# Attention with low-rank FFN on eight cores: probabilities turned by DMA, FFN moved between the scores and the weighted sum

## The chip, the cores and the metric

The kernel runs on the 8 cores of one Trainium2 chip, every core on its own share of the rows. A core has a matrix engine (TensorE, PE in the profile, with PEld for its weight loads), VectorE (DVE), ScalarE (ACT), GpSimd (POOL) and SyncE (SP). Here SP does nothing but issue DMAs, one after another in program order, and POOL issues the DMAs that convert from 32-bit to bf16, besides one small power operation per norm. The metric is the device time of one execution in microseconds, that of the slowest core.

## The reference

```python
x = _layernorm(x + attn(x))            # causal attention, 4 batches of 8192 rows of 1024
x = _layernorm(x + ffn(x))
# attn: q, k, v = x Wq, x Wk, x Wv; softmax(mask(q k^T) / 32) v Wo      (all 1024 wide)
# ffn:  gelu((x U1) V1 + b1) U2 V2 + b2        (1024 -> 256 -> 4096 -> 256 -> 1024)
```

## The kernel before, in words

Weights are folded first: M = Wq Wk^T / 32 and W = Wv Wo, so the scores are (x M) x^T and the attention's output is ((P x) W) divided by the row sum. Two cores share a batch; each owns half of the 128-row blocks. A core's 4096 rows are worked on in 8 groups (g = 0 to 7) of 512 rows. Group g looks at 2g + 2 chunks of 512 keys: 2g whole ones and the two on the diagonal, of which a 128-row block j needs only 128 (j + 1) columns.

For one group the matrix engine does, in this order: z = (x M) of the group (8 tiles of 512 columns, `z_tile`), the scores S = z x^T chunk by chunk (`score_tiles`, 4 tiles a chunk), the turning of the probabilities by multiplying with the identity (`turn_tile`, four 128x128 blocks a tile), the weighted sum O = x^T P^T (`values_chunk`, 8 tiles e, each summed over all chunks), the product with W (8 tiles, "wo"), then the rows after the first norm turned in the same way ("xt"), and the FFN: "p1" (x U1), 32 rounds of `hidden` and `down`, and the last product "f" with V2. Group g + 1's z and its first score chunk stand between pieces of group g's FFN part: z after wo, the first score chunk after the FFN rounds and before f.

The softmax is done with one maximum per tile: DVE takes the row maximum of a score tile (`row_max`), ACT the exponential with the row sum (`exps`), and once a row block has all its tiles, ACT computes factors against the group's maximum (`fac`), by which DVE multiplies the probabilities (`rescale`). Then a tile is turned on PE into PSUM, and ACT and DVE copy it back in place.

PSUM has 8 banks of 512 columns: 6 in a ring that all tiles pass through in turn, and 2 for accumulation (the 8 tiles e of O two at a time, and the FFN's 256-wide sum q2). A tile's claim waits until the bank's previous tile has been copied out. Order is written out by hand on every engine; semaphores connect them.

x comes from HBM as bf16 copies, xtb (keys along the free axis, 8 KB rows) and xnb (rows of 2 KB), which POOL's converting DMAs write (`cast_xt`, `cast_xn`: 1 MB and 2 MB of result). In group g POOL issues those of group g + 2, right behind the first norm's power operations. SP loads 1 MB chunks into a ring of 5 slots (`load_scores`, `load_values`); each load waits for the last use of its slot. One chunk of group 1 (keys of chunk 1) is read back from xtb to a place of its own, "c1", and waits there for the FFN's sum of group 0.

Of the kernel before, what the change touches and what calls it, by code (L numbers as in the profile page):

```python
# [15 lines left out]
NG = 8  # L16
RB = 6
SLOTS = 5

# [11 lines left out]
def turn_order(g):  # L31

    n = 2 * g + 2
    first = [(c, j) for c in range(2) for j in range(3)] + [(c, 3) for c in range(2)]
    return first + [(c, j) for c in range(2, n) for j in range(4)]


def n_units(g):
    return (g + 4) // 4


def psum_numbers():


    ring, ring_out, acc, acc_out, count = {}, [], {}, [], {}

    def put(number, out, key, by):
        count[by] = count.get(by, 0) + 1
        number[key] = len(out)
        out.append((by, count[by]))  # L50

    def product(name, h, n_ring):
        for e in range(8):
            put(ring if e < n_ring else acc, ring_out if e < n_ring else acc_out, (name, h, e),
                name + ("_act" if e % 2 == 0 else "_dve"))

    def z(g, f):
        put(ring, ring_out, ("z", g, f), "z")

    def scores(g, ts):  # L60
        for t in ts:
            for j in range(4):
                put(ring, ring_out, ("s", g, t, j), "exp")

    def turned_x(g, c):
        for j in range(4):
            for h in range(2):
                put(ring, ring_out, ("xp", g, c, j, h), "xp_act" if h == 0 else "xp_dve")
# [4 lines left out]
    for f in range(6):  # L73
        z(0, f)
    turned_x(0, 1)
    for f in range(6, 8):
        z(0, f)
    scores(0, range(2))
    product("w", 0, 8)
    for g in range(NG):  # L80
        if g > 0:
            scores(g, range(1, 2 * g + 2))
        for c, j in turn_order(g):
            put(ring, ring_out, ("t", g, c, j), "turn_dve" if j % 2 == 0 else "turn_act")
        for e in range(8):
            put(acc, acc_out, ("av", g, e), "ot_act" if e % 2 == 0 else "ot_dve")
        if g == 0:
            product("w", 1, 8)
            turned_x(1, 0)
        for j in range(4):  # L90
            for h in range(2):
                put(ring, ring_out, ("wo", g, j, h), "x1")
        if g == 0:
            turned_x(1, 1)
        if g + 1 < NG:
            for f in range(6):
                z(g + 1, f)
        for j in range(4):
            for h in range(2):
                put(ring, ring_out, ("xt", g, j, h), "xt")  # L100
        if g + 1 < NG:
            z(g + 1, 6)
        for rc in range(2):
            put(ring, ring_out, ("p1", g, rc), "p1")
        if g + 1 < NG:
            z(g + 1, 7)
        for rc in range(2):
            put(acc, acc_out, ("q2", g, rc), "q2")
        for fc in range(32):
            put(ring, ring_out, ("h", g, fc), "gelu")  # L110
        if g + 1 < NG:
            scores(g + 1, range(1))
        for j in range(4):
            for h in range(2):
                put(ring, ring_out, ("f", g, j, h), "r2")
    return ring, ring_out, acc, acc_out


RING, RING_OUT, ACC, ACC_OUT = psum_numbers()
# [6 lines left out]
def stream_numbers():  # L126
# [4 lines left out]
    used = [("full", RING[("s", 1, 2, 3)] + 1)] + [("acc", ACC[("av", 1, 7)] + 1)] * 4  # L131
    for g in range(2, NG):
        for t, c in enumerate(score_chunks(g)):
            number[("s", g, t)] = len(used)
            used.append(("full", RING[("s", g, t, 3)] + 1))
        nu = n_units(g)
        order = [(e, u) for u in range(nu) for e in range(2)]
        order += [(e, u) for e in range(2, 8) for u in range(nu)]
        for e, u in order:
            number[("v", g, e, u)] = len(used)  # L140
            if u == nu - 1:
                used.append(("acc", ACC[("av", g, e)] + 1))
# [4 lines left out]


STREAM, USED = stream_numbers()


# [24 lines left out]
def build_program():  # L176
    nc = bass.Bass("TRN2", target_bir_lowering=False)

    xt_d = nc.dram_tensor("xt", [16, 128, 4096], F32, kind="ExternalInput")
    xn_d = nc.dram_tensor("xn", [8, 8, 128, 1024], F32, kind="ExternalInput")  # L180
# [17 lines left out]
    xnb = nc.dram_tensor("xnb", [8, 8, 128, 1024], BF16, kind="Internal")  # L198
    mscr = nc.dram_tensor("mscr", [128, 8192], BF16, kind="Internal")

    ctx = contextlib.ExitStack()
    with ctx:
        E = ctx.enter_context
        P = E(nc.sbuf_tensor("p_sb", [128, 32768], BF16))
# [5 lines left out]
        zt = E(nc.sbuf_tensor("zt", [128, 4096], BF16))  # L210
        ot = E(nc.sbuf_tensor("ot", [128, 4096], BF16))
        x1 = E(nc.sbuf_tensor("x1", [128, 4096], F32))
        q2_sb = E(nc.sbuf_tensor("q2_sb", [128, 1024], BF16))
# [24 lines left out]
        m_sb = P[:, 24576:32768]  # L238
        x16 = P[:, 0:4096]
        x1t = P[:, 4096:8192]  # L240
        p1_sb = P[:, 8192:9216]
        h_sb = P[:, 9216:13312]

        xt1 = 16384
        c1 = 8192
# [8 lines left out]
        s_full, s_acc, s_unit = S("full"), S("acc"), S("unit")  # L254
# [11 lines left out]
        d_ms, d_ml, d_xo, d_c1 = S("d_ms"), S("d_ml"), S("d_xo"), S("d_c1")  # L266
        d_out, d_last = S("d_out"), S("d_last")
# [6 lines left out]
        used_by = {"full": s_full, "acc": s_acc, "unit": s_unit}  # L274

        def blocks(c, j, n):

            return bass.AP(P, c * 2048 + j * 128, [[32768, 128], [512, n], [1, 128]])
# [52 lines left out]
        def turned_to(g, c, j, h):  # L331

            t, cols, at = (ring, SLOTS * 4096, 0) if g == 0 else (P, 32768, xt1)
            return bass.AP(t, at + c * 4096 + h * 2048 + j * 128, [[cols, 128], [512, 4], [1, 128]])

        def tile_full(eng, key):

            if key in RING:
                eng.wait_ge(s_full, RING[key] + 1)
                return ps[RING[key] % RB]  # L340
            eng.wait_ge(s_acc, ACC[key] + 1)
            return ps[RB + ACC[key] % 2]
# [4 lines left out]
        def _(g):  # L347
# [5 lines left out]
            def cast_xn(gg):  # L353
                g.dma_start(out=xnb.ap()[gg].rearrange("e k m -> (e k) m"),
                            in_=xn_d.ap()[gg].rearrange("e k m -> (e k) m")).then_inc(d_cn[gg], 16)
# [24 lines left out]
            cast_xn(0)  # L380
            cast_xn(1)
# [6 lines left out]
            for gi in range(NG):  # L388
                for j in range(4):
                    rstd_of(j, s_mv1, s_rs1, 4 * gi + j + 1)  # L390
                if gi + 2 < NG:
                    cast_xt(2 * gi + 4)
                    cast_xt(2 * gi + 5)
                    cast_xn(gi + 2)
                for j in range(4):
                    rstd_of(4 + j, s_mv2, s_rs2, 4 * gi + j + 1)
                if gi < NG - 1:
                    for j in range(4):
                        g.wait_ge(s_ln2, 4 * gi + j + 1)
                        g.dma_start(out=out_d.ap()[4 * gi + j],  # L400
                                    in_=x1[:, j * 1024:(j + 1) * 1024]).then_inc(d_out, 16)

        @blk.sync
        def _(s):
# [14 lines left out]
            def load_values(g, e, u):  # L419
                n, off = claim(("v", g, e, u))  # L420
                g0, g1 = 4 * u, min(4 * u + 4, g + 1)
                s.dma_start(
                    out=ring[:, off:off + (g1 - g0) * 1024].rearrange("p (g m) -> p g m", g=g1 - g0),
# [715 lines left out]
```

## Time and profile before

| | us |
|---|---|
| three runs | 1695.79, 1700.13, 1967.97 |
| median | 1700.13 |
| span of the profiled execution, slowest core (2) | 1695.2 |
| spans of the 8 cores | 1687.4 to 1695.2 |
| PE busy / DVE busy / ACT busy on core 2 | 1575.7 / 674.8 / 623.6 |

The profiled execution's own time is its span and the start and end around it; the run of 1695.79 us is the one that fits it, 0.6 us above the span. The slowest of the three runs is far off the other two and is left aside. Each row of the profile names an engine, a line of the kernel before, the tiles written and read, how many instructions were merged (x), and in brackets the idle time before it with what ended it.

### The profile page before, as it was taken

The numbers are of one execution on the slowest core, as the hardware profiler recorded it, in microseconds if no ns is written. First come the engines' busy times: TensorE is split into PE (matmuls) and PEld (weight loads), VectorE is DVE, ScalarE is ACT, GpSimd is POOL, SyncE is SP. The second block draws the span as 40 slices with busy tenths as digits, with TensorE's granted clock in tenths as the row PEclk, the third lists the DMA queues.
The fourth block names the chain that finished last, engine by engine and source line by source line (L and its number), as shares of the span: only waits on it lengthen the run. The fifth ranks groups of instructions, "written<-read, shape, count | busy, mean of one in ns | idle before, by whom it ended". The sixth has DMA issues, their size and how long they took to land.

```text
span 1695.2 us, 26259 instructions; the slowest of 8 cores (1687.4 to 1695.2 us)
## 1 busy us (share of the span) xinstructions
PE 1575.7 (93%) x8505; PEld 780.7 (46%) x8672; DVE 674.8 (40%) x1394; ACT 623.6 (37%) x1255; POOL 97.5 (6%) x137
## 2 busy tenths in 40 slices
PE   7888949999999999999999999999999999999985
PEld 2444424445444544454444454444454454454432
DVE  2435244172536251650525521453520535361053
ACT  3532621742355126440264420554420264441033
POOL 0111011010100010100101000110000001000000
PEclk9999979999999999999999999999999999999988
DMA  9899973845646546516755246645246215424301
GB/s 291 261 246 154 123 182 100 100 150 177 121 100 199 171 103 95 197 46 196 177 88 199 101 148 225 78 130 182 96 144 217 99 45 204 150 100 150 124 1 50
DMA packets 72046, 242.47 MB, mean 143 GB/s; under 512 B 4960, under 2 KB 10224, under 8 KB 61296
## 3 DMA queue, kind: packets, MB, share of 16 engines
q1 hardware_dynamic: 60320, 190.86, 33.5%
q0 software_dynamic: 11600, 49.93, 19.9%
q8 instruction: 80, 1.31, 0.3%
q14 instruction: 46, 0.38, 0.1%
HBM read 252.40 MB, written 52.43 MB: 180 GB/s over the span
## 4 chain that ended last, share of the span: by engine, by line
PE 88%; DMA 4%; issue 2%; ACT 2%; DVE 2%; DVEq 1%; SPq 0%; another core or an unknown queue 0%; ACTq 0%
PE ps L620 27%; PE ps L588 26%; PE ps L746 7%; PE ps L738 6%; PE ps L693 6%; PE ps L572 6%; PE ps L604 3%; DMA p_sb<-xtb 2%; PE ps L724 2%; PE ps L772 1%; PE ps L562 1%; DMA wf<-xo 1%; ACT p_sb L879 1%; PE ps L550 1%; DMA wf<-wkt 1%
## 5 line engine op out<-in xcount | busy, mean ns | idle before, releaser
L620 PE MATMUL ps<-p_sb,x_ring 128*128 128x512 bf16 (+3 forms) x2243 | 465.8, 362 | 12.6 <-ACT p_sb L859 4.0
L588 PE MATMUL ps<-x_ring,zt 128*128 128x512 bf16 (+2 forms) x2166 | 445.7, 362 | 2.3 <-ACT zt L782 0.4
L620 PEld LDWEIGHTS ps<-p_sb,x_ring 128*128 128x128 bf16 x2304 | 217.9, 98 | 236.6 <-issue 14.5
L588 PEld LDWEIGHTS ps<-x_ring,zt 128*128 128x128 bf16 x2208 | 211.4, 98 | 228.2 <-issue 0.5
L792 ACT ACTIVATE p_sb<-ps,nm 128x512 bf16<-128x512 f32 (+3 forms) x288 | 187.3, 651 | 283.8 <-DVE nm L917 283.7
L917 DVE TENSOR_REDUCE nm<-ps 128x1 f32<-128x512 f32 (+3 forms) x288 | 184.5, 645 | 214.1 <-PE ps L588 213.1
L894 ACT ACTIVATE p_sb<-ps,b_sb 128x512 bf16<-128x512 f32 x256 | 171.6, 688 | 37.4 <-PE ps L738 36.4
L1033 DVE CAST ot<-ps 128x512 bf16<-128x512 f32 x32 | 22.1, 692 | 344.0 <-PE ps L620 344.0
L746 PE MATMUL ps<-p_sb,wf 128*128 128x512 bf16 x501 | 146.3, 379 | 10.1 <-ACT p_sb L894 9.5
L738 PE MATMUL ps<-p_sb,wf 128*128 128x512 bf16 x502 | 146.3, 379 | 1.2 <-ACT p_sb L782 0.6
L385 POOL TENSOR_TENSOR rstd<-vpe,mhalf 128x1 f32<-128x1 f32 x64 | 47.6, 744 | 1461.6 <-DVE vpe L951 1461.6
L782 ACT ACTIVATE ot<-ps 128x512 bf16<-128x512 f32 x32 | 19.1, 597 | 289.5 <-PE ps L620 289.5
L1064 DVE CAST q_sb<-ps 128x512 bf16<-128x512 f32 x16 | 10.3, 686 | 289.3 <-PE ps L746 289.3
L859 ACT ACTIVATE p_sb<-ps 128x512 bf16<-128x512 bf16 (+1 forms) x144 | 77.2, 571 | 100.6 <-PE ps L604 100.2
L693 PE MATMUL ps<-wvo,ot 128*128 128x512 bf16 x498 | 110.4, 379 | 0.9 <-issue 0.2
L782 ACT ACTIVATE zt<-ps 128x512 bf16<-128x512 f32 x64 | 38.7, 605 | 194.0 <-PE ps L572 194.0
L572 PE MATMUL ps<-x_ring,p_sb 128*128 128x512 bf16 x436 | 98.8, 379 | 3.2 <-ACT x_ring L817 1.2
L604 PE MATMUL ps<-idb,p_sb 128*128 128x128 bf16 x1056 | 73.4, 220 | 19.8 <-DVE p_sb L928 16.4
L947 DVE BATCH_NORM_STATS2 bst<-x 128x6 f32<-128x512 f32 x128 | 82.4, 685 | 6.5 <-issue 0.9
L604 PEld LDWEIGHTS ps<-idb,p_sb 128*128 128x128 bf16 x1056 | 65.4, 98 | 39.0 <-issue 24.6
L746 PEld LDWEIGHTS ps<-p_sb,wf 128*128 128x128 bf16 x512 | 50.0, 98 | 72.0 <-issue 14.5
L928 DVE TENSOR_SCALAR p_sb<-p_sb,fac 128x512 bf16<-128x512 bf16 (+3 forms) x288 | 82.8, 337 | 0.1
(74 smaller groups left out, 980.0 us busy)
## 6 DMA issues: line engine op xcount, KB each, us to landing
x_ring<-xtb SPq DMA_DIRECT2D x67, 1024.0 KB, 5.7
x_ring<-xnb SPq DMA_DIRECT2D x48, 1024.0 KB, 5.4
x<-xo SPq DMA_DIRECT2D x32, 512.0 KB, 9.1
xnb<-xn POOLq DMA_DIRECT2D x8, 2048.0 KB, 37.8
out<-x POOLq DMA_DIRECT2D x28, 512.0 KB, 7.1
xtb<-xt POOLq DMA_DIRECT2D x12, 1024.0 KB, 22.7
x_ring<-xnb SPq DMA_DIRECT2D x16, 768.0 KB, 4.6
wf<-wvt SPq DMA_DIRECT2D x8, 512.0 KB, 17.7
```

Source lines behind the costliest of these rows:

```text
L572: mm = t.matmul(ps[b][:, :], m_sb[:, ec * 1024 + f * 128:ec * 1024 + (f + 1) * 128], xs[:, off + ec * 512:off + (ec + 1) * 512], start=(ec ...
L588: mm = t.matmul(ps[b][:, 0:w], zt[:, ec * 512 + j * 128:ec * 512 + (j + 1) * 128], xs[:, off + ec * 512:off + ec * 512 + w], start=(ec == ...
L604: mm = t.transpose(psb[b][:, k * 128:(k + 1) * 128], P[:, p0:p0 + 128], idb[:, :])
L620: mm = t.matmul(ps[b][:, q0:512], ring[:, off + k * step:off + k * step + 128], P[:, p0 + q0:p0 + 512], start=(c == 0 and k == 0), stop=(c ...
L693: mm = t.matmul(ps[b][:, :], ot[:, e * 512 + j * 128:e * 512 + (j + 1) * 128], wvo[:, e * 1024 + h * 512:e * 1024 + (h + 1) * 512], start= ...
L738: mm = t.matmul(ps[b][:, :], v1_sb[:, rc * 4096 + fc * 128:rc * 4096 + (fc + 1) * 128], p1_sb[:, rc * 512:(rc + 1) * 512], start=(rc == 0) ...
L746: mm = t.matmul(ps[b][:, :], u2_sb[:, fc * 256 + rc * 128:fc * 256 + (rc + 1) * 128], h_sb[:, (fc % 8) * 512:(fc % 8 + 1) * 512], start=(f ...
L792: sc.activation(blocks(c, j, w // 128), b[:, 0:w].rearrange("p (n k) -> p n k", k=128), AF.Exp, bias=nm[:, k:k + 1], scale=1.0, accum_out= ...
L894: sc.activation(h_sb[:, (fc % 8) * 512:(fc % 8 + 1) * 512], b[:, :], AF.Gelu_apprx_tanh, bias=b1_sb[:, fc:fc + 1]).then_inc(out_of["gelu"], 1)
L917: v.tensor_reduce(nm[:, k:k + 1], src[:, 0:width(g, c, j)], AX.X, ALU.max, negate=True).then_inc(s_nm, 1)
L928: v.tensor_scalar(pv, pv, fac[:, j * 16 + ti:j * 16 + ti + 1], None, ALU.mult).then_inc(s_scaled, 1)
L947: v.bn_stats(bst[:, j * 12 + h * 6:j * 12 + (h + 1) * 6], half(j, h))
```

## The change

From group 2 on the probabilities are turned by DMA transposes from SBUF to SBUF, issued by SP: a chunk is one transfer of 16 blocks of 128x128 (512 KB) or, on the diagonal, four smaller ones. Source and destination lie two chunks apart in the probability buffer (`rows`, `SHIFT`), so the transfer of chunk c waits until that of chunk c - 2 has landed. Groups 0 and 1 still turn on PE, as do the rows after the first norm in all groups (`X1_ON_TENSOR`). The weighted sum runs over the chunks once, with all 8 tiles e open in 8 banks; f of the group before uses the two accumulation banks in its first steps (`sum_order`). The FFN of group g - 1 moves to behind the scores of group g, its "xt" to behind the first score chunk, its "p1" ahead of the last two. POOL holds back the conversions of group g + 2 until the transposes of group g have landed. The first four conversions of rows to xnb are replaced by stores from SBUF, c1 is loaded once W is done, and half as much of M is saved and read back.

```diff
+def sum_order(g):
+    steps, behind, at = [], [], 0
+    for c in range(2 * g + 2):
+        for e in range(8):
+            if e > 5 and at < 4:
+                behind.append(("sum", c, e))
+                continue
+            steps.append(("sum", c, e))
+            if at < 4 and len(steps) == 2 + 5 * at:
+                steps.append(("v2", at, None))
+                at += 1
+                if at == 4:
+                    steps += behind
+                    behind = []
+    return steps
...
+            def turn_chunk(g, c):
+                s.wait_ge(s_scaled, SCALED[(g, c, 3)])
+                if c > 1:
+                    s.wait_ge(d_pt[c % 2], TURNED[(g, c - 2)])
+                for k in range(4) if c >= 2 * g else (0,):
+                    p0, w = c * 2048 + k * 640, (4 - k) * 128 if c >= 2 * g else 2048
+                    s.dma_start_transpose(
+                        out=P[:, p0:p0 + w].rearrange("p (n q) -> p n q", q=128),
+                        in_=P[:, p0 + SHIFT * 2048:p0 + SHIFT * 2048 + w]).then_inc(d_pt[c % 2], 16)
...
+                for c in range(5):
+                    load_values(g, c)
+                turned = 0
+                for c in range(5, nt):
+                    while turned < min(nt, 2 + 2 * c):
+                        turn_chunk(g, turned)
+                        turned += 1
+                    load_values(g, c)
+                    if c == min(nt - 1, 8):
+                        load_xo(g)
...
             for gi in range(NG):
+                if gi > 0:
+                    if gi + 2 < NG:
+                        if gi not in ON_TENSOR:
+                            for c in (2 * gi, 2 * gi + 1):
+                                g.wait_ge(d_pt[c % 2], TURNED[(gi, c)])
+                        cast_xt(2 * gi + 4)
+                        cast_xt(2 * gi + 5)
+                        cast_xn(gi + 2)
+                    for j in range(4):
+                        rstd_of(4 + j, s_mv2, s_rs2, 4 * gi - 3 + j)
...
             s.wait_ge(d_ct[1], 16)
-            s.wait_ge(s_acc, ACC[("q2", 0, 1)] + 1)
+            s.wait_ge(s_full, FULL[("w", 1, 7)])
             s.dma_start(out=P[:, c1:c1 + 4096], in_=xtb.ap()[1]).then_inc(d_c1, 16)
...
                 if g > 0:
-                    for ti in range(1, nt):
+                    for ti in range(nt):
+                        if ti == nt - 2:
+                            narrow(g - 1)
                         score_tiles(g, ti)
+                        if ti == 0 and g - 1 in X1_ON_TENSOR:
+                            turned_x1(g - 1)
+                    ffn(g - 1)
...
+                else:
+                    for what, c, e in sum_order(g):
+                        if what == "v2":
+                            last_product(g - 1, c)
+                        else:
+                            if e == 0:
+                                t.wait_ge(d_pt[c % 2], TURNED[(g, c)])
+                            values_chunk(g, e, c)
```

PE in group 2, from the last score tile on, before (L604 turns, L620 sums; the waits are in brackets: scaled is DVE's multiplication, o_turn the copies back):

```order
L588 MATMUL ps<-x_ring,zt 128x512 [waits o_exp]
L588 MATMUL ps<-x_ring,zt 128x512 x7
L604 MATMUL ps<-idb,p_sb 128x128 [waits o_exp,scaled]
L604 MATMUL ps<-idb,p_sb 128x128 x3
...
L620 MATMUL ps<-p_sb,x_ring 128x512 [waits o_turn_dve,o_turn_act,d_slot0,o_q2]
L620 MATMUL ps<-p_sb,x_ring 128x512 x3
```

The same place now, with the FFN's start (L787 hidden, L795 down), its end, and the sum (L741) with the last product of the group before (L820); d_pt counts landed transposes:

```order
L710 MATMUL ps<-x_ring,zt_ot 128x512 x7
L787 MATMUL ps<-p_q,wf 128x512 [waits o_exp,o_p1]
...
L795 MATMUL ps<-h_sb,wf 128x512 [waits o_gelu,o_ot_act]
...
L741 MATMUL ps<-p_sb,x_ring 128x512 [waits d_pt0,d_slot0,o_gelu]
L741 MATMUL ps<-p_sb,x_ring 128x512 x3
L741 MATMUL ps<-p_sb,x_ring 128x512 [waits d_slot0,o_gelu]
...
L820 MATMUL ps<-v_sb,p_q 128x512 [waits o_q2] x3
```

The identity products between scores and sum are gone; the FFN stands there, and the sum waits for transposes.

POOL around group 2, before (L385 is the norm's power operation, mv1 and mv2 the statistics of first and second norm):

```order
L385 TENSOR_TENSOR rstd<-vpe,mhalf 128x1 [waits mv1] x4
L351 DMA xtb<-xt 32x16384 x2
L354 DMA xnb<-xn 64x16384
L385 TENSOR_TENSOR rstd<-vpe,mhalf 128x1 [waits mv2] x4
L400 DMA out<-x 128x1024 [waits ln2] x4
```

and now:

```order
L470 TENSOR_TENSOR rstd<-vpe,mhalf 128x1 [waits mv1] x4
L436 DMA xtb<-xt 32x16384 [waits d_pt0,d_pt1]
L436 DMA xtb<-xt 32x16384
L439 DMA xnb<-xn 64x16384
L470 TENSOR_TENSOR rstd<-vpe,mhalf 128x1 [waits mv2] x2
L486 DMA out<-x 128x1024 [waits ln2]
```

The conversions wait for the transposes, and the second norm's power operations and the stores of the output stand behind them.

## Rows read from the trace of the kernel before

**Rows 1.** Page: engines' busy time, and the chain that ended last.

```profile
PE 1575.7 (93%) x8505; PEld 780.7 (46%) x8672; DVE 674.8 (40%) x1394; ACT 623.6 (37%) x1255; POOL 97.5 (6%) x137
PE 88%; DMA 4%; issue 2%; ACT 2%; DVE 2%; DVEq 1%; SPq 0%; another core or an unknown queue 0%; ACTq 0%
```

**Rows 2.** Windows, end of scores to start of wo, groups 2 to 7; header names columns.

```profile
core 2: us, PE busy (x) PEld busy (x) DVE busy (x) ACT busy (x) POOL busy (x), PEclk, DMA share, GB/s
380.20:428.70 48.50, 44.26 (x278) 24.18 (x284) 14.05 (x45) 9.91 (x20) 0.00 (x0) 0.96 0.60 194
...
1491.60:1615.10 123.50, 118.97 (x743) 63.24 (x758) 31.49 (x104) 20.77 (x40) 0.00 (x0) 1.00 0.34 120
sum 512.10, PE 487.17 PEld 260.62 DVE 136.35 ACT 93.98 POOL 0.00; mean PE 81.20 PEld 43.44 DVE 22.73 ACT 15.66 POOL 0.00
```

**Rows 3.** Chain of waits, group 7: start us, us; sum from tile 2, first wo.

```profile
1535.90 7.50 PE ps L620 x34
...
1615.15 10.74 PE ps L693 x49
```

**Rows 4.** PE timeline, group 6: start us, us, instructions; one round of turning.

```profile
1218.02 1.06 PE L604 MATMUL ps<-idb,p_sb 128*128 128x128 bf16 x16
1218.91 1.89 PE L620 MATMUL ps<-p_sb,x_ring 128*128 128x512 bf16 x8
```

**Rows 5.** Timeline, all engines: FFN start of group 5, softmax end of group 6.

```profile
1086.73 1.28 ACT L894 ACT_TABLE_LOAD   x1
1088.96 0.59 PE L746 MATMUL ps<-p_sb,wf 128*128 128x512 bf16 x2 [1.22 <-ACT p_sb L894]
...
1210.93 0.69 DVE L917 TENSOR_REDUCE nm<-ps 128x1 f32<-128x512 f32 x1 [0.77 <-PE ps L588]
1212.39 0.30 ACT L798 ACTIVATE fac<-nm,nmf 128x14 f32<-128x14 f32 x1
```

**Rows 6.** PE timeline: first scores of group 0, p1 of group 5.

```profile
64.07 0.41 PE L588 MATMUL ps<-x_ring,zt 128*128 128x128 bf16 x2 [0.39 <-ACT zt L782]
...
1080.68 3.61 PE L724 MATMUL ps<-p_sb,u_sb 128*128 128x512 bf16 x16 [0.67 <-ACT p_sb L879]
```

**Rows 7.** Chain of waits: four xt copies on ACT in group 5.

```profile
1078.32 2.12 ACT p_sb L879 x4
```

**Rows 8.** PE timeline, group 0 to 1: z, FFN, first scores, f, c1's chunk.

```profile
145.92 1.87 PE L572 MATMUL ps<-p_sb 128*128 128x512 bf16 x4 [0.48 <-DVE p_sb L975]
...
168.79 1.89 PE L738 MATMUL ps<-p_sb,wf 128*128 128x512 bf16 x8
...
198.30 0.22 PE L588 MATMUL ps<-p_sb,zt 128*128 128x128 bf16 x1 [0.34 <-issue]
...
203.41 3.62 PE L772 MATMUL ps<-v_sb,q_sb 128*128 128x512 bf16 x15
...
236.78 10.02 PE L588 MATMUL ps<-p_sb,zt 128*128 128x512 bf16 x31 [18.28 <-DMA p_sb<-xtb]
```

**Rows 9.** DMA issues: KB each, median us to landing, issued 140 to 240.

```profile
xtb<-p_sb SPq DMA_DIRECT2D x1, 1024.0 KB, 45.3
...
p_sb<-xtb SPq DMA_DIRECT2D x1, 1024.0 KB, 38.5
```

**Rows 10.** DMA queues, 210 to 220: packets, MB, share of 16 engines.

```profile
q0 software_dynamic: 41, 1.05, 91.8%
q1 hardware_dynamic: 39, 0.32, 12.4%
```

**Rows 11.** POOL timeline: conversions issued in group 1.

```profile
295.06 1.79 POOL L351 DMA_DIRECT2D xtb<-xt  x2
```

**Rows 12.** DMA issues, whole run: KB each, median us from issue to landing.

```profile
xnb<-xn POOLq DMA_DIRECT2D x8, 2048.0 KB, 37.8
x_ring<-xnb SPq DMA_DIRECT2D x48, 1024.0 KB, 5.4
x_ring<-xnb SPq DMA_DIRECT2D x8, 512.0 KB, 4.2
```

More of the change, by code:

```diff
@@ L67, in turned_x, with turned_x1, narrow, ffn @@
             for h in range(2):
-                put(ring, ring_out, ("xp", g, c, j, h), "xp_act" if h == 0 else "xp_dve")
+                put(("xp", g, c, j, h), "xp_act" if h == 0 else "xp_dve")
+    def turned_x1(g):
+        for j in range(4):
+            for h in range(2):
+                put(("xt", g, j, h), "xt")
+    def narrow(g):
+        for rc in range(2):
+            put(("p1", g, rc), "p1")
+    def ffn(g):
+        for fc in range(32):
+            if fc == 3:
+                for rc in range(2):
+                    claim(("q2", g, rc), "q2", "acc")
+            put(("h", g, fc), "gelu")
+        for rc in range(2):
+            done(("q2", g, rc))
+    def last_product(g, kind):
+        for j in range(4):
+            for h in range(2):
+                put(("f", g, j, h), "r2", kind)
     product("m", 0, RB)
@@ L95, in psum_numbers @@
         if g + 1 < NG:
[L96 to L119, printed above, removed]
+            z(g + 1)
+    turned_x1(NG - 1)
+    narrow(NG - 1)
+    ffn(NG - 1)
+    last_product(NG - 1, "ring")
+    return bank, before, out, full
+BANK, BEFORE, OUT, FULL = psum_numbers()
 SCALED = {}
@@ L149, with turned_numbers @@
 STREAM, USED = stream_numbers()
+def turned_numbers():
+    landed, total = {}, [0, 0]
+    for g in range(NG):
+        if g not in ON_TENSOR:
+            for c in range(2 * g + 2):
+                total[c % 2] += 16 if c < 2 * g else 64
+                landed[(g, c)] = total[c % 2]
+    return landed
+TURNED = turned_numbers()
 def slot(n):
@@ new lines, in last_product @@
+            def last_product(g, j):
+                if g == 0 and j == 0:
+                    t.wait_ge(d_v2, 16 * 3)
+                for h in range(2):
+                    b = claim(("f", g, j, h))
+                    for rc in range(2):
+                        if j == 0 and h == 0:
+                            emptied(("q2", g, rc))
+                        mm = t.matmul(ps[b][:, :],
+                                      q2_sb[:, rc * 512 + j * 128:rc * 512 + (j + 1) * 128],
+                                      v2_sb[:, rc * 1024 + h * 512:rc * 1024 + (h + 1) * 512],
+                                      start=(rc == 0), stop=(rc == 1))
+                    mm.then_inc(s_full, 1)
@@ L778, in _ @@
+            narrow(NG - 1)
+            ffn(NG - 1)
+            for j in range(4):
+                last_product(NG - 1, j)
         @blk.scalar
@@ L925, in rescale @@
                 ti = score_chunks(g).index(c)
[L926 removed]
+                pv = rows(g, c, j, width(g, c, j) // 128)
                 v.wait_ge(s_fac, 4 * g + j + 1)
```

601 lines of the change are left out of this document (318 added, 283 removed).

## The prediction

> **What bounds the kernel now.** Read the engines' busy time first: TensorE is busy 93% of the span, VectorE 40%, ScalarE 37%; the chain of waits then gives TensorE 88% of the chain [rows 1]. So time is won by taking work off TensorE or by closing its gaps, and lost wherever it has to wait for something new. The windows, cut from the end of a group's scores to the start of wo, show the stage that the change rebuilds: in groups 2 to 7 it lasts 512.1 us, of which TensorE is busy 487.2, with a granted clock of 1.00 except 0.96 in group 2 [rows 2].
>
> The sum is made against the profiled execution, 1695.8 us (span 1695.2 and 0.6 around it); the median of the runs is 4.3 us above that, so 1666 us is 2% under the median and 1734 is 2% over, about what a measurement can tell from no change.
>
> **1. The turning leaves the stage.** The six tiles e = 2 to 7 of group 7 take 1615.15 - 1535.90 = 79.25 us [rows 3]. They are 6 x (14 x 4 + 2 x 2.5) = 366 whole matmuls, 0.2165 us each. The sum alone is 64g + 40 whole matmuls in group g, 1968 in groups 2 to 7, or 426.1 us. 512.1 - 426.1 = **86.0 us** go. As a cross-check: 984 identity products at 0.89/16 us (1218.02 to 1218.91 [rows 4]) are 54.7 us, and the windows' idle time is 24.9 [rows 2]; together 79.6. In group 1 the turning stays, but the softmax's end is no longer in front of it: 2 us more.
>
> **2. FFN start, -7 us.** The FFN now starts behind the last score tile. ScalarE's last factor ends at 1212.69, 1.76 us after VectorE took up that tile at 1210.93; then come a table load of 1.28 us and a gelu of 0.69 [rows 5], so the first gelu is out after some 4.0 us, with TensorE's own four hidden tiles covering 8 x 0.2165 = 1.7. The gap is 2.25 us where it is now 1.22: 7 x 1.03.
>
> **3. z into scores, -3 us; xt, -4 us.** z and the first scores now touch in every group, as in group 0, where that cost 0.39 us [rows 6]: 7 x 0.39. The eight xt tiles stand behind four score tiles whose exponentials ScalarE has not finished; at 2.12/4 = 0.53 us a copy [rows 7] the ring lets TensorE on about 1.3 us late, where it now waits 0.67 [rows 6]: 7 x 0.6.
>
> **4. Chunk c1, -23 us.** This load is the one large wait on a DMA now: it is issued at 198.05, takes 38.5 us [rows 9], and TensorE idles 18.28 us before 236.78 [rows 8]. The queues show why: while POOL's conversions run, 41 of their packets and 39 of SP's pass in 10 us, one for one, though they hold 92% of the engines' time and SP's 12% [rows 10]. With the change the load stands right behind the store of the last turned x chunk, which took 45.3 us from 146 on under the same conversions [rows 9], so it lands near 226 (both take some 80 us together). But TensorE comes to it earlier. Up to the wait it now does without the FFN (168.79 to 198.30, 29 us) and f (3.5) [rows 8], and arrives near 187 instead of 218.5. It starts on c1's chunk 11 us earlier than before, with 33.6 us of FFN and f (and 1 us of step 2) still to do: -23. The bounds: -34, if the load lands no earlier than now; +16, if it lands before 187.
>
> **5. The crossbar.** No row shows a DMA transpose. The nearest rows are plain loads: 512 KB land in 4.2 us [rows 12]. Two chunks are in flight at a time, so a chunk every 2.1 us is what I take; 4.2 is the other end, and a gain is excluded, as nothing goes faster with the transfers. Let S be the end of a group's scores. The transposes start near S + 3 (factors, first multiplications), the FFN ends at S + 30 (27.7 and the gap of step 2). VectorE's multiplications and the second norm lie beside the FFN and the sum, with 136 us busy in the 512 [rows 2]. At 2.1 us the last of 16 chunks lands at S + 37, when the sum is on its first chunk. Nothing waits for them.
>
> **6. Conversions, -4 us.** They move from the quiet time after wo to behind the last transpose: S + 3 + 2.1 n for n chunks, lasting 40 us as now (issued 295.06 [rows 11], the last landing about 38 us after its issue [rows 12]). That is where the sum loads its 1 MB value chunks, in rows of 2 KB, 32 packets to a DMA engine. Taken from row 10, each waits for one of POOL's, so a value load hardly moves until the conversions are over. Five chunks lie ready; the sixth is needed at S + 30 + 3.5 (f) + 34.6 = S + 68 and lands at S + 46.5 + 2.1 n. Only n = 12 (group 5) is late, by 3.7 us.
> The Trainium skill (DMA: Bandwidth & Descriptors, Queues, rings and completion order) states that an engine changes queues at whole packets of some 9 to 17 descriptors. By that a value load would need two to four turns, and this term would be 0, the sum 4 us better. The row shows one 8 KB row a turn, and I go by it.
>
> **The sum:** 86 + 2 - 7 - 3 - 4 - 23 - 4 = 47 us less: 1695.8 - 47, or about **1650 us**. The last group's tail does the same work as before and is costed at nothing: behind the last FFN stand the same adds, statistics and stores.
>
> **The rivals.**
>
> *The startup loss is not there (0.12).* If c1 lands by the time that TensorE needs it, step 4 turns from -23 to +16: 1611 us. For it speaks that the load is issued some 50 us sooner; against it that the store in front of it and the same conversions are in the same queues.
>
> *The conversions hold the sum back (0.20).* At 3.5 us a chunk they start later and the sixth value chunk is late by 2, 6.5, 13.5 and 20.5 us in groups 2 to 5, 42 in all instead of 4: 1688 us, no change that can be told. For it: two transfers in flight need not overlap fully. Against it: the 1 MB load's 5.4 us against the 512 KB load's 4.2 [rows 12] says that most of a landing is latency, which overlaps.
>
> *The crossbar is the bound, and the kernel is slower (0.20).* The place is POOL and SP: POOL waits for the last transpose with the second norm's power operations behind it, VectorE waits for those, holds f's two banks, and TensorE stops at f's fourth piece; and SP issues the sixth value load only behind 12 transposes. At 4.2 us a chunk the late value chunks cost 6, 12, 20.5 and 29 us: 1714. At 5 us they cost 96.5, and groups 6 and 7 lose 10 more behind SP's order: 1752. Slower by over 2% begins near 4.6 us. Against it: the rate of plain transfers. For it: blocks of 128x128 must be written in 256-byte pieces, and nothing here shows how fast.
> The Trainium skill speaks against the change: its page VectorE: DVE Perf Modes (The three transpose paths) gives 1309 ns for a 128x128 block by DMA; 16 of them in a row would be an estimated 21 us a chunk, and the six groups some 800 us slower. Another page (Advanced Engine Details and Errata, X-Bar Transpose) says that such DMAs are as fast as ordinary ones. No run here shows either. If blocks do go through one by one, the end of a group's turning bounds it, at n times a chunk instead of the sum's 6.9 us a chunk; I hold 0.04 of the 0.20 for so slow a case.
>
> The forecast itself has 0.45, and 0.03 is left for what none of these names.
>
> **How the numbers follow.** The time is that of the forecast, 1650; its own range, from the terms of steps 2, 3 and 4, is 1635 to 1672. The range of the prediction goes from the startup rival's 1611 to 1716, just past the crossbar at 4.2 us; beyond it lie the slower part of the last rival and the remainder, 0.2 together. Faster by over 2% (under 1666): 0.41 of the forecast's 0.45 and the 0.12, so 0.53. Within 2%: 0.04, the conversions' 0.20 less 0.01, and 0.04 of the crossbar's: 0.27. Slower: the rest, 0.20.
>
> **What would show it.** Step 1: in the new trace the stretch from FFN end to wo lasts 0.2165 us x (64g + 40) and 3.5 for f, with no idle TensorE. Step 2: about 2.2 us in front of the first down product. Step 4: idle time on DMA p_sb<-xtb near 40 us, ending near 226. Step 5: transposes landing about every 2 us, TensorE never waiting for d_pt. Step 6: waits on value loads in group 5 alone. It is wrong if transposes land more than 3 us apart, if TensorE's idle time names a value load in groups 3 and 4 or VectorE's waits name POOL's power operation in the sum, or if c1's wait is gone.

## The result and the profile after

The changed kernel takes 1734.53 us (median of five runs), the kernel before, run beside it, 1696.97. The medians, here and in the experiments, contain disturbed runs, which the ratios leave out; the ratio is **1.0154 [1.0135, 1.0173]**, slower by 1.5%. The forecast was 1650, the range 1611 to 1716. The profiled execution took 1723.38 us, 1721.8 of it the span of core 7.

The first thing to read is the span of each core, since the slowest one makes the time:

```profile
core 0: 1670.2 us, clock 0.972
core 1: 1718.1 us, clock 0.959
core 2: 1652.3 us, clock 0.974
core 3: 1707.7 us, clock 0.957
core 4: 1648.0 us, clock 0.976
core 5: 1709.7 us, clock 0.957
core 6: 1681.6 us, clock 0.964
core 7: 1721.8 us, clock 0.958
```

Before, all eight lay between 1687.4 and 1695.2. Now one core of each pair (0 and 1, 2 and 3, ...) is 40 to 62 us longer than the other, and the shortest, core 4, has the span that the prediction's sum gives (1695.2 - 47 = 1648.2; the last part shows how far that is luck). So cores 4 and 7 are compared below. The page (of core 7) answers to [rows 1]:

```profile
PE 1540.1 (89%) x7688; PEld 727.8 (42%) x7688; DVE 637.1 (37%) x1254; ACT 554.1 (32%) x1129; POOL 98.5 (6%) x135
PE 79%; DMA 11%; another core or an unknown queue 2%; ACT 2%; issue 2%; SPq 2%; DVE 1%; DVEq 1%; POOL 0%; POOLq 0%; ACTq 0%
```

TensorE is busy 36 us less than before, but DMA has gone from 4% to 11% of the chain. To place it, three stretches of the span are cut at the first wo product of groups 0, 1, 5 and 7. The columns are those of [rows 2]. First core 2 of the kernel before, then cores 4 and 7 of the changed one:

```profile
126.06:276.32 150.26, 121.76 (x656) 60.31 (x668) 58.47 (x121) 54.96 (x105) 10.68 (x15) 0.91 0.83 131
276.32:1051.70 775.38, 748.19 (x4065) 372.29 (x4145) 319.95 (x668) 291.93 (x600) 45.84 (x60) 1.00 0.55 145
1051.70:1615.15 563.45, 548.77 (x2973) 271.67 (x3032) 214.96 (x454) 196.37 (x420) 20.48 (x27) 1.00 0.42 133
```

```profile
125.60:294.49 168.89, 125.16 (x670) 60.82 (x670) 57.06 (x114) 56.99 (x113) 11.94 (x15) 0.87 0.77 137
294.49:1036.92 742.43, 720.82 (x3617) 342.04 (x3616) 301.73 (x596) 253.63 (x528) 45.59 (x60) 1.00 0.65 175
1036.92:1570.69 533.77, 525.08 (x2577) 246.12 (x2576) 196.89 (x394) 164.48 (x361) 19.74 (x24) 1.00 0.54 157
```

```profile
134.87:310.52 175.65, 123.97 (x669) 60.49 (x670) 57.04 (x114) 57.07 (x113) 11.74 (x15) 0.86 0.74 128
310.52:1110.89 800.37, 733.84 (x3617) 345.18 (x3616) 301.73 (x596) 253.71 (x528) 45.51 (x60) 0.96 0.65 163
1110.89:1644.66 533.77, 525.09 (x2578) 246.04 (x2576) 196.90 (x394) 164.36 (x361) 19.72 (x24) 1.00 0.55 157
```

| us, against before | start to wo 0 | c1 (wo 0 to 1) | groups 2 to 5 | groups 6, 7 | tail | span |
|---|---|---|---|---|---|---|
| core 4 | -0.5 | +18.6 | -33.0 | -29.7 | -2.7 | -47.2 |
| core 7 | +8.8 | +25.4 | +25.0 | -29.7 | -2.9 | +26.6 |

Groups 6 and 7, which have no conversions beside them, cost the same on both to 0.01 us. The 73.8 us between the two cores are 57.9 in groups 2 to 5, 9.3 at the start and 6.8 at c1. What TensorE waited for in groups 2 to 5 and at c1, from the waits of core 7, and the value loads' row of core 4:

```profile
PE ps L741 <- DMA x_ring<-xnb: 45.1, 4, 13.0
PE ps L710 <- DMA p_sb<-xtb: 39.5, 1, 39.5
...
PE ps L741 <- DMA x_ring<-xnb: 1.1, 1, 1.1
```

On core 7 there are four waits on a value chunk, one in each of the groups with conversions. In TensorE's timeline they stand in the middle of the sum (first c1, as in [rows 8], then three of the four):

```profile
234.05 6.28 PE L710 MATMUL ps<-p_sb,zt_ot 128*128 128x512 bf16 x21 [39.46 <-DMA p_sb<-xtb]
...
461.26 6.81 PE L741 MATMUL ps<-p_sb,x_ring 128*128 128x512 bf16 x32 [10.89 <-DMA x_ring<-xnb]
...
636.79 17.36 PE L741 MATMUL ps<-p_sb,x_ring 128*128 128x512 bf16 x96 [12.49 <-DMA x_ring<-xnb]
...
835.91 24.36 PE L741 MATMUL ps<-p_sb,x_ring 128*128 128x512 bf16 x101 [13.05 <-DMA x_ring<-xnb]
```

The fourth is 8.69 us. On core 4 one wait of 1.1 us, in group 5, is left of these, and c1's is 31.77. Behind each of the four the granted clock is between its two levels for 10 to 14 us (windows from a wait's end, columns as above, the granted clock third from the end):

```profile
461.26:471.50 10.24, 10.24 (x49) 5.30 (x50) 3.52 (x5) 2.39 (x4) 0.00 (x0) 0.77 0.96 307
636.79:650.50 13.71, 13.71 (x70) 6.83 (x71) 0.00 (x0) 0.05 (x1) 0.00 (x0) 0.88 0.98 335
835.91:849.60 13.69, 13.69 (x51) 5.68 (x52) 0.00 (x0) 0.00 (x0) 0.00 (x0) 0.80 1.03 358
1064.96:1075.20 10.24, 10.24 (x36) 4.12 (x37) 0.00 (x0) 0.00 (x0) 0.00 (x0) 0.75 1.03 377
```

A wait is followed by a stretch in which the clock is still partly at 1.2 instead of 2.4 GHz: 10.24 x 0.23 + 13.71 x 0.12 + 13.69 x 0.20 + 10.24 x 0.25 = 9 us more. In the windows of groups 2 to 5 above, the same 3617 products keep TensorE busy 733.84 us on core 7 (clock 0.96) and 720.82 on core 4 (1.00). So of the 57.9 us, 44 are the waits and 13 the clock: 9 of these behind the waits, and some 4 elsewhere, whose cause stays open. 1 us remains unassigned.

Why the chunk is late in group 2 of core 7: SP's and POOL's rows (transposes issued, gate released, conversions issued, value load issued), then what landed from 411 on:

```profile
384.82 23.04 SPq L526 DMA_TRANSPOSE p_sb<-p_sb  x12
409.56 1.05 POOL L436 DMA_DIRECT2D xtb<-xt  x2 [79.91 <-DMA p_sb<-p_sb]
432.34 0.37 SPq L515 DMA_DIRECT2D x_ring<-xnb  x1
```

```profile
xnb<-xn POOLq DMA_DIRECT2D x1, 2048.0 KB, 42.9
...
x_ring<-xnb SPq DMA_DIRECT2D x1, 1024.0 KB, 28.8
```

The scores end at 382.26 (S). The gate opens at S + 27.3, the conversions land at S + 71, the value load at S + 79, and TensorE needed it at S + 68. While the load was under way, 433 to 449, the queues stood like this:

```profile
q0 software_dynamic: 48, 1.57, 88.1%
q1 hardware_dynamic: 32, 0.07, 3.8%
```

Two rows of 2 KB per DMA engine in 16 us, beside three of POOL's packets of 32 KB: the picture of [rows 10]. In all four groups of core 7 the first value load that is issued beside the conversions lands 6.6 to 7.6 us after the large conversion has landed. Core 4 has the same gate (S + 26.9), but there the large conversion took 29.4 us and the load landed 17.4 us after its issue, in time.

### The profile page after: what moved, and what is told of

It is laid out like the page before. It is cut to its first block, busy times and chain, and to the rows that moved or that the text cites. A ratio compares the mean times of both kernels' runs of the same rounds, so it can differ in the third digit from the quotient of the medians.

```text
span 1721.8 us, 23539 instructions; the slowest of 8 cores (1648.0 to 1721.8 us)
## 1 busy us (share of the span) xinstructions
PE 1540.1 (89%) x7688; PEld 727.8 (42%) x7688; DVE 637.1 (37%) x1254; ACT 554.1 (32%) x1129; POOL 98.5 (6%) x135
## 4 chain that ended last, share of the span: by engine, by line
PE 79%; DMA 11%; another core or an unknown queue 2%; ACT 2%; issue 2%; SPq 2%; DVE 1%; DVEq 1%; POOL 0%; POOLq 0%; ACTq 0%
PE ps L710 26%; PE ps L741 22%; DMA x_ring<-xnb 7%; PE ps L694 7%; PE ps L908 6%; PE ps L795 6%; PE ps L787 6%; PE ps L774 2%; DMA wf<-xo 1%; PE ps L684 1%; SPq L526 1%; PE ps L820 1%; DMA p_sb<-p_sb 1%; PE ps L672 1%
## 5 line engine op out<-in xcount | busy, mean ns | idle before, releaser
L741 PE MATMUL ps<-p_sb,x_ring 128*128 128x512 bf16 (+3 forms) x2304 | 475.6, 368 | 51.6 <-DMA x_ring<-xnb 45.1
L710 PE MATMUL ps<-x_ring,zt_ot 128*128 128x512 bf16 (+3 forms) x2208 | 448.7, 363 | 3.4 <-ACT zt_ot L930 2.7
L741 PEld LDWEIGHTS ps<-p_sb,x_ring 128*128 128x128 bf16 x2304 | 222.9, 99 | 301.4 <-issue 72.3
L710 PEld LDWEIGHTS ps<-x_ring,zt_ot 128*128 128x128 bf16 x2208 | 210.7, 98 | 231.4 <-issue 5.2
L930 ACT ACTIVATE zt_ot<-ps 128x512 bf16<-128x512 f32 x96 | 57.3, 597 | 688.4 <-PE ps L741 524.4
L1018 ACT ACTIVATE h_sb<-ps,b_sb 128x512 bf16<-128x512 f32 x256 | 172.2, 688 | 42.8 <-PE ps L787 41.7
L795 PE MATMUL ps<-h_sb,wf 128*128 128x512 bf16 x512 | 151.1, 385 | 17.3 <-ACT h_sb L1018 17.3
L787 PE MATMUL ps<-p_q,wf 128*128 128x512 bf16 x512 | 151.3, 385 | 0.6 <-ACT p_q L930 0.6
L908 PE MATMUL ps<-wvo,zt_ot 128*128 128x512 bf16 x512 | 111.8, 379 | 0.0
L795 PEld LDWEIGHTS ps<-h_sb,wf 128*128 128x128 bf16 x512 | 50.6, 99 | 81.7 <-issue 25.4
L787 PEld LDWEIGHTS ps<-p_q,wf 128*128 128x128 bf16 x512 | 50.7, 99 | 62.3 <-issue 4.5
L1126 DVE CAST p_q<-ps 128x512 bf16<-128x512 f32 x16 | 10.3, 686 | 164.7 <-PE ps L795 164.7
L940 ACT ACTIVATION_READ_ACCUMULATOR p_sb<-ps,nm 128x1 f32 x288 | 56.8, 197 | 0.0
## 6 DMA issues: line engine op xcount, KB each, us to landing
xtb<-xt POOLq DMA_DIRECT2D x12, 1024.0 KB, 22.2
xnb<-xn POOLq DMA_DIRECT2D x6, 2048.0 KB, 42.4
```

The source lines that it names most:

```text
L710: mm = t.matmul(ps[b][:, 0:w], zt[:, ec * 512 + j * 128:ec * 512 + (j + 1) * 128], xs[:, off + ec * 512:off + ec * 512 + w], start=(ec == ...
L741: mm = t.matmul(ps[b][:, q0:512], ring[:, v0:v0 + 128], P[:, p0 + q0:p0 + 512], start=(c == 0 and k == 0), stop=(c == end and k == 3))
L787: mm = t.matmul(ps[b][:, :], v1_sb[:, rc * 4096 + fc * 128:rc * 4096 + (fc + 1) * 128], p1_sb[:, rc * 512:(rc + 1) * 512], start=(rc == 0) ...
L795: mm = t.matmul(ps[b][:, :], u2_sb[:, fc * 256 + rc * 128:fc * 256 + (rc + 1) * 128], h_sb[:, (fc % HS) * 512:(fc % HS + 1) * 512], start= ...
L908: mm = t.matmul(ps[b][:, :], ot[:, e * 512 + j * 128:e * 512 + (j + 1) * 128], wvo[:, e * 1024 + h * 512:e * 1024 + (h + 1) * 512], start= ...
L940: sc.activation(rows(g, c, j, w // 128), b[:, 0:w].rearrange("p (n k) -> p n k", k=128), AF.Exp, bias=nm[:, k:k + 1], scale=1.0, accum_out ...
```

## The experiments

The theory: POOL's conversions, moved into the sum by the gate, hold the value loads up (A). Its rivals: the transposes themselves hold something up, or the loss belongs to the new order of the work and stays wherever the conversions run. A second question is c1, a third what it is in the conversions that holds a load.

**1. The gate.** POOL no longer waits for the transposes, so that the conversions run one group earlier, behind the first norm as in the kernel before.

```diff
-                        if gi not in ON_TENSOR:
-                            for c in (2 * gi, 2 * gi + 1):
-                                g.wait_ge(d_pt[c % 2], TURNED[(gi, c)])
                         cast_xt(2 * gi + 4)
```

> POOL no longer waits for the transposes before the conversions of groups 4 to 7; they then go out right behind the first norm's power operations, in the quiet time after wo, one group earlier than they are needed. Theory A (conversions in the sum hold the value loads back, one packet for one): TensorE's waits on x_ring<-xnb go from 45 us to under 4 us on the slowest core, the half-clock stretches behind them go too; c1's wait stays at 32 to 40 us; the cores of a pair come together, slowest near 1655, time about 1658 us. Rival B (the two cores of a pair fight for HBM in the sum whatever POOL does): one core of each pair still waits 20 us or more on value loads, time over 1700. Rival C (what costs is the second norm's power operation behind the gate, by which VectorE is late): only VectorE's 9 us of waits on POOL go, time about 1712.

Measured: 1671.59 us, ratio 0.9834 [0.9798, 0.9871]; spans 1644 to 1669. The value waits are gone from the waits of TensorE on the slowest core, c1's is left:

```profile
PE ps L707 <- DMA p_sb<-xtb: 39.4, 1, 39.4
```

The place of the conversions costs the changed kernel some 3% (1.0154 to 0.9834). The transposes, which run as before, leave TensorE no wait of their own.

**2. c1 first.** The conversions for groups 2 and 3 are issued only when c1 has landed; the gate stays.

```diff
-            cast_xt(4)
-            cast_xt(5)
-            cast_xn(2)
...
+                if gi == 0:
+                    g.wait_ge(d_c1, 16)
+                    cast_xt(4)
+                    cast_xt(5)
+                    cast_xn(2)
```

> Only the start: the conversions of groups 2 and 3 are issued by POOL behind the landing of c1; the gate stays. Theory A: the store ahead of c1 and c1 itself no longer share the queues with conversions, c1's wait goes from 39.5 us to under 5, value-load waits stay at some 45 us on one core of a pair; time about 1690 us. Rival (c1's load is slow because the store in front of it is, whatever POOL does): c1's wait stays over 20 us, time about 1715.

Measured: 1692.77 us, ratio 0.9946 [0.9924, 0.9968]. c1's load on core 7, and what TensorE waits for there:

```profile
p_sb<-xtb SPq DMA_DIRECT2D x1, 1024.0 KB, 8.5
...
PE ps L743 <- DMA x_ring<-xnb: 57.2, 4, 16.7
```

c1 lands 8.5 us after its issue, and TensorE no longer waits for it on any core; the waits on value chunks stay. So the two losses are separate, and c1's alone is worth some 2% (1.0154 to 0.9946).

**3. Both edits together.**

> Both edits together. Theory A: they add up, no wait on a DMA over 5 us in steady state, all cores near 1620, time about 1625 us. Rival B: 1665 or more.

Measured: 1632.4 us, ratio 0.96 [0.9563, 0.9637], spans 1610 to 1631. The one wait on a DMA that is left to TensorE on its slowest core is

```profile
PE ps L709 <- DMA x_ring<-xtb: 4.2, 2, 4.0
```

**4. The gate at the first transpose.** POOL waits for the first chunk of the group instead of the last, so that transposes and conversions run side by side.

```diff
-                            for c in (2 * gi, 2 * gi + 1):
-                                g.wait_ge(d_pt[c % 2], TURNED[(gi, c)])
+                            g.wait_ge(d_pt[0], TURNED[(gi, 0)])
```

> POOL waits for the first transposed chunk of the group only, so the conversions of groups 4 to 7 run beside the transposes of groups 2 to 5 and are over before the sixth value chunk is needed. Theory A (packet for packet): the transposes, in pieces of 256 bytes, all but stand still for the 25 to 42 us of the conversions; TensorE waits for transposed chunks 20 us or more per group in groups 2 to 5; time 1740 to 1800 us. Rival B (only HBM is fought for; transposes stay inside SBUF): transposes land as before, every 3.3 us, value loads are clear of conversions, time about 1660.

Measured: 1750.07 us, ratio 1.0262 [1.0203, 1.0321]. On core 2, besides c1:

```profile
PE ps L740 <- DMA p_sb<-p_sb: 33.0, 4, 11.4
PE ps L740 <- DMA x_ring<-xnb: 30.5, 2, 16.2
```

Now TensorE waits for transposes, which it never did with the gate: 5.4 to 33.0 us in all on the eight cores, where theory A expected 20 or more in each group and B none. Where the gate belongs is not nearer to the transposes but away from them, as in experiment 1.

**5. Small packets.** Whether the value load is held by packets or by bytes: the same conversions at the same places, in an order in which neighbouring rows don't join, so that a packet writes 2 KB instead of 32 KB.

```diff
...
-                g.dma_start(out=xnb.ap()[gg], in_=xn_d.ap()[gg]).then_inc(d_cn[gg], 16)
+                def r(t):
+                    return t.ap()[gg].rearrange("(a b) m -> b a m", a=2)
+                g.dma_start(out=r(xnb), in_=r(xn_d)).then_inc(d_cn[gg], 16)
```

> The changed kernel with one difference: POOL's conversions of xtb and xnb (same bytes, same places in the program, gate kept) walk x in an order in which neighbouring rows of 1024 elements do not lie next to each other, so that their packets write 2 KB instead of 32 KB. In the changed kernel, core 7, 420 to 450 us: SP's queue passed 35 packets in 30 us, of the value load's 512, and POOL's 128. Theory A (a DMA engine gives each queue one packet a turn, so a 2 KB row of a load waits for a 32 KB packet of a conversion): the load now gets every second turn at equal size, lands in 10 to 15 us instead of 28.8, and TensorE's waits on value loads fall from 45.1 us to under 5 on every core; c1, with 8 KB rows, lands soon after its issue, and its wait falls from 39.5 to under 10; the time is 1720 - 45 - 20 (half clock after them) - 30 (c1) = about 1630, ratio 0.955 to 0.975. Theory B (bytes: the conversions take the memory's or the engines' rate, whatever the packets): both waits stay within a third of what they were, 1700 to 1735. Theory C (small packets slow the conversions themselves past 60 us for 4 MB): value waits gone but the next group's scores or z wait for xtb, 1690 to 1750.

Measured: 1668.52 us, ratio 0.9863 [0.9794, 0.9931]. c1's wait is gone on all cores. On core 7, the queues from 395 to 401 us, with the value load under way, and TensorE's wait:

```profile
q0 software_dynamic: 242, 0.50, 55.0%
q1 hardware_dynamic: 240, 0.49, 42.0%
```

```profile
PE ps L745 <- DMA x_ring<-xnb: 27.1, 9, 6.5
```

242 packets against 240, now of equal size, so half the bytes: with the 48 and 32 above, at unequal sizes, this is the turn packet by packet of theory A. But A expected under 5 us of value waits and some 1630 us, and there are 27.1 us in nine pieces (3.2 to 27.1 on the eight cores). The load takes 21.0 us, and the large conversion lasts 50.2 us instead of 42.4 (medians). The packets explain c1's wait and a part of the value waits. That the rest is the time that 4 MB of conversions take beside the loads is argued, not shown by this experiment alone; with the conversions moved away as well (experiment 6) it is gone.

**6. Experiments 3 and 5 together.**

> Conversions in quiet time and behind c1 (the third experiment's kernel, 1632.4 us) together with 2 KB packets. If nothing that TensorE waits for is held up by conversions any more in that kernel (4.2 us of waits on loads of x on its slowest core), the packets change nothing: 1632 within 5 us. If small packets lengthen the conversions so that they reach the sum or the next scores, 5 to 30 us slower. If the few us left on loads of keys were held by large packets, up to 5 us faster.

Measured: 1622.45 us, ratio 0.956 [0.9526, 0.9595]. Beside experiment 3 (0.96 [0.9563, 0.9637], on another chip) the intervals overlap, so no gain of the small packets can be told here. Value waits are gone but for 1.3 us on one core. Both beat both kernels.

**7. The kernel before, with c1 first.** The kernel before has a c1 wait too. How much of the gain is the change's?

```diff
+                if gi == 0:
+                    g.wait_ge(d_c1, 16)
                 if gi + 2 < NG:
                     cast_xt(2 * gi + 4)
```

> The kernel before with one line added: POOL issues the conversions for group 2 only when c1 has been read back. It tells how much of the 1632 us of the third experiment's kernel belongs to the change, and how much to the read-back that the kernel before already waited for (18.28 us). Theory A (the conversions of group 2 hold c1 up): the wait falls to under 3 us and the half-clock stretch behind it goes, 1700 - 18 - 5 = about 1677, ratio 0.98 to 0.99; the change is then worth 1677 - 1632 = 45 us in the slowest core. Rival (the conversions of groups 0 and 1, issued at 123 us and left where they are, hold it up): the wait stays above 10 us, 1690 to 1700.

Measured: 1679.69 us, ratio 0.9897 [0.9867, 0.9928]; no wait of TensorE on a DMA is left on any core. On the same chip experiment 6 has 1622.45: **the change is worth 50 to 57 us** once the conversions hold nothing up (3.4% by the two ratios; 3.0%, or 50 us, with experiment 3's, whose packets are large like the kernel before's).

**8. Whole diagonals.** Why the gate opens at S + 27 and not at S + 16, as step 5 gives for six chunks: a diagonal chunk is four transfers, 18 in group 5 for 12 chunks. Here it is one, of 16 blocks, some of which nobody reads.

```diff
...
-                for k in range(4) if c >= 2 * g else (0,):
-                    p0, w = c * 2048 + k * 640, (4 - k) * 128 if c >= 2 * g else 2048
+                for k in (0,):
+                    p0, w = c * 2048, 2048
```

> The changed kernel with each diagonal chunk turned by one transfer of 16 blocks instead of four of 4, 3, 2 and 1 times 4 blocks... that is n transfers in a group instead of n + 6, and 384 KB more turned (blocks that nobody reads; POOL clears a part of the buffer once, at the start, that they would read unwritten). In the changed kernel, core 7, SP is busy issuing them: 12 in 23.0 us in group 2, 18 in 38.7 us in group 5, 2.1 us for a whole chunk in group 6, 1.2 to 1.3 us for a diagonal piece, and POOL's gate opens 24.7 us (n = 6) to 40.4 us (n = 12) behind the first. Theory A (SP's issuing sets the pace, so the eight diagonal pieces cost 10 to 12 us where two whole ones cost about 5): the gate opens 5 to 8 us earlier in groups 2 to 5, the waits on value loads on the slowest core fall from 45.1 us in all to about 16, 1685 to 1700. Theory B (the bytes turned set the pace, 2.7 MB in 24.7 us, 5.8 MB in 40.4): the gate opens no earlier, or 2 to 3 us later, 1720 to 1745. Theory C (the value loads' lateness has nothing to do with when the gate opens): gate earlier, waits above 35 us.

Measured: 1718.0 us, ratio 1.0088 [1.0053, 1.0124]. On core 7, group 5, first the changed kernel's transposes and gate, then those of this run, then its waits:

```profile
983.95 38.70 SPq L526 DMA_TRANSPOSE p_sb<-p_sb  x18
...
1024.32 1.05 POOL L436 DMA_DIRECT2D xtb<-xt  x2 [137.33 <-DMA p_sb<-p_sb]
```

```profile
976.16 34.91 SPq L527 DMA_TRANSPOSE p_sb<-p_sb  x12
1013.93 1.05 POOL L436 DMA_DIRECT2D xtb<-xt  x2 [134.72 <-DMA p_sb<-p_sb]
```

```profile
PE ps L742 <- DMA x_ring<-xnb: 37.0, 4, 10.3
```

From the first issue to the open gate 20.9, 27.5, 31.4 and 37.8 us in groups 2 to 5, against 24.7, 30.6, 34.7 and 40.4 in the changed kernel: 3 us earlier, half of what A expected; B expected none. A whole chunk costs 3.1 to 3.5 us, and a diagonal one in four pieces some 1.6 more. The value waits of core 7 are 7.8, 9.5, 10.3 and 9.4 us in groups 2 to 5, against 10.9, 12.5, 13.1 and 8.7: 3 us less in groups 2 to 4, as much as the gate is earlier (3 to 4 us), and nothing in group 5. In total A's 16 us are missed, and what theory C expected (above 35) is met: 37.0 on core 7, and 45.6 on core 3, this run's slowest, where the large conversion takes 37.9 us in group 5. So the gate's time counts, but this experiment alone does not show that it makes most of the loss.

**9. Halves.** Each whole chunk in two transfers.

```diff
...
-                for k in range(4) if c >= 2 * g else (0,):
-                    p0, w = c * 2048 + k * 640, (4 - k) * 128 if c >= 2 * g else 2048
+                for k in range(4) if c >= 2 * g else range(2):
+                    p0, w = (c * 2048 + k * 640, (4 - k) * 128) if c >= 2 * g else (c * 2048 + k * 1024, 1024)
```

> The changed kernel with each whole chunk turned by two transfers of 8 blocks instead of one of 16, so 2n + 4 transfers in a group instead of n + 6: 16, 20, 24 and 28 in groups 2 to 5 instead of 12, 14, 16 and 18; the same blocks and bytes. Theory A (a fixed cost for each transfer that SP issues, about 1 us, and as much again for a whole chunk's 16 blocks): the gate opens 2 to 5 us later in group 2 and 5 to 10 us later in group 5, value loads wait 10 to 30 us more in all, 1730 to 1760. Theory B (cost by blocks or bytes): the gate opens within 2 us of where it did, 1715 to 1740.

Measured: 1764.59 us, ratio 1.0179 [1.0143, 1.0216], the changed kernel's 1.0154 within its interval. The gate opens 25.1, 30.6, 35.5 and 42.8 us behind the first issue, within 1 us in three groups and 2.4 later in group 5, with up to 28 transfers instead of 18. For whole chunks, then, it is not the number of transfers that sets the pace but the blocks (theory B); the small pieces of the diagonal do cost more (experiment 8). The changed kernel's own row for 983 to 1008 us, in which it only transposes, shows where they run:

```profile
q1 hardware_dynamic: 17099, 5.20, 109.0%
```

17,099 packets of 300 bytes on average keep all 16 engines full.

## Why the prediction was wrong

**Step 1 held, but for group 5.** From the end of the FFN to wo, core 4 (the windows that answer to [rows 2]; groups 2 and 7, and the sum of all six):

```profile
396.56:437.01 40.45, 39.94 (x210) 19.55 (x208) 18.58 (x36) 2.24 (x4) 6.25 (x8) 1.00 0.96 212
...
1461.18:1570.69 109.51, 109.00 (x530) 50.90 (x528) 18.67 (x36) 2.23 (x4) 6.22 (x8) 1.00 0.59 174
sum 456.23, PE 449.13 PEld 211.83 DVE 111.70 ACT 13.43 POOL 41.89; mean PE 74.85 PEld 35.30 DVE 18.62 ACT 2.24 POOL 6.98
```

Predicted were 426.1 and 6 x 3.46 for f, or 446.9; 9 us of the 86 did not come. Five groups are 0.4 to 0.7 us above their share, group 5 is 6.8 above it.

**Steps 2 and 3 held but for xt.** Core 7's timeline, the FFN's start in group 2, the first scores and the xt tiles of group 1:

```profile
386.52 0.59 PE L795 MATMUL ps<-h_sb,wf 128*128 128x512 bf16 x2 [2.38 <-ACT h_sb L1018]
...
171.39 0.40 PE L710 MATMUL ps<-p_sb,zt_ot 128*128 128x128 bf16 x2 [0.39 <-ACT zt_ot L930]
...
177.56 1.36 PE L757 MATMUL ps<-idb,p_sb 128*128 128x128 bf16 x12 [0.70 <-ACT p_sb L940]
```

2.38 for 2.25, 0.39 for 0.39. xt stalls 0.70 where some 1.3 were taken against 0.67 before, so its 4 us were not lost.

**Step 4 held within 8 us.** The wait was to be near 40 us and end near 226: 31.8 ending at 217.6 on core 4, 39.5 ending at 234.0 on core 7, whose first wo came 9 us later. The stretch loses 18.6 and 25.4 us for a predicted 23 or so. Experiments 2 and 5 show that the mechanism was right as well: out of the conversions' way, or among small packets, TensorE does not wait for c1.

**Step 5 failed in its size.** The step took 2.1 us a chunk from plain loads [rows 12] and set it against a rival at 3.5. In steady state it is 3.1 to 3.5 (experiment 8), and the two diagonal chunks go in eight pieces: S + 27.3 for a predicted S + 15.6 in group 2, S + 42.9 for S + 28.2 in group 5. The 21 us a chunk for which the prediction held 0.04 do not show either. That TensorE never waits for a transpose in the sum was right.

**Step 6 is the term that failed, and where the time went.** Its mechanism was right: on core 7, in group 2, the sixth chunk was needed at S + 68 as predicted, and landed only behind the conversions. Its inputs were not: the conversions began 12 to 15 us later than step 5 had it, and the load landed some 7 us behind them where 3.5 were taken. So the prediction charged 4 us, in group 5 alone, and core 7 lost 45.1 in waits in four groups and 9 by the clock behind them. On core 4 the term came out nearly as predicted (1.1 us, in group 5 alone), but by luck: its gate was as late, and its large conversions took 22.7 to 29.4 us instead of about 38. The forecast's own rival, *the conversions hold the sum back*, had 42 us of waits, and with its chance of 0.20 it was the one that happened. (By step 6's own sum its 2 us in group 2 should be none: S + 46.5 + 21 lies ahead of S + 68.) Its 1688 us missed the clock (13), the 9 us that core 7 is late at its first wo, and the 7 that it loses more than core 4 at c1. Its shape was off too: it had the waits growing with n, from 2 to 20.5, but they are 10.9, 12.5, 13.1 and 8.7, while the large conversion takes 42.9, 41.8, 37.0 and 32.8 us in groups 2 to 5. The prediction had held the conversions at 40 throughout. In group 5 TensorE also comes to the sixth chunk 7 us later itself (S + 75).

The rule that step 6 set aside, that of the Trainium skill (DMA: Bandwidth & Descriptors, Queues, rings and completion order: whole packets of some 9 to 17 descriptors to a turn), does not show here: from 433 to 449 us an engine passed two of SP's rows beside three of POOL's packets, where such a turn would have passed at least nine rows. The equal counts of experiment 5 alone (242 and 240) would fit either.

**The rival with the power operation** (POOL behind the last transpose, VectorE, f) is there in group 5, at a small price. Core 7:

```profile
1028.12 1.19 PE L820 MATMUL ps<-v_sb,p_q 128*128 128x512 bf16 x4 [1.69 <-DVE x L1132]
1031.98 24.29 PE L741 MATMUL ps<-p_sb,x_ring 128*128 128x512 bf16 x104 [2.66 <-DVE x L1132]
```

Core 4 has the same two waits there, 0.76 and 2.67 us; they are part of the 6.8 us that it has too much in group 5.

**Slower by 1.5% instead of faster by 2.9%**, then, is 47 us gained on a core that converts fast, and 74 lost again on the slowest: 58 in groups 2 to 5 (steps 5 and 6, and the clock), 9 at the start and 7 at c1, which no step had. The last two, and the split of the pairs, are not explained by an experiment. That core 4 meets the 47 so closely is luck in part: by the steps, groups 2 to 7 should have gained 70 us (86, less six of the seven groups' 7, 3 and 4, less step 6's 4) and gained 62.7, the stretch of c1 lost 18.6 for 23, and the tail, costed at nothing, gained 2.7.

## What to carry to other kernels

A transfer that is moved must be priced with what it will run beside: 4 MB of conversions, beside the loads of the sum and of c1, turned a gain of 50 to 57 us into a loss, and moving them away from both restored it. When two queues share the DMA engines, count packets before bytes; small packets in the background transfer freed c1 here and eased the value loads, but moving the transfer away did more. And price several copies of a program by the slowest of them: here the sum for one core was met by the fastest of the eight, and the slowest took 74 us more.

## What was not expected of the hardware

- **One core of each pair converts slower, and it is not always the same one.** The median 1 MB conversion to xtb took 12.8 us on core 4 and 19.3 on core 5, 13.4 on core 6 and 22.2 on core 7; in experiment 1 it was core 4 that had 23.6 and core 5 13.7. In each of the four pairs of the changed kernel, and in experiments 1, 3 and 5, the slow core is the one whose first wo comes later (125.6 and 132.1 us on cores 4 and 5). The kernel before has unequal pairs too (22.5 and 13.2 us on cores 6 and 7), at spans of 1690.9 and 1687.4. The Trainium skill (DMA: Bandwidth & Descriptors, Bandwidth) says that two cores of one HBM domain, both streaming, get about half of its rate each. The trace shows unequal conversion times instead; it does not show what rate of that memory each core had, and no run here takes a core's partner away, so the cause stays open.
- **Turning 512 KB from SBUF to SBUF takes 3.1 to 3.5 us in a stream**, an estimated 150 to 170 GB/s from that, in packets of 300 bytes on average that fill all 16 DMA engines (17,099 packets, 5.20 MB in 25 us). It does not run beside conversions without loss: experiment 4 had TensorE wait up to 33.0 us for it.
- **A wait of 9 to 13 us costs 1.6 to 2.7 us more behind it**, in the clock (0.75 to 0.88 granted over the next 10 to 14 us).
